# A decoder layer on one core: the two looped engine programs, TensorE's and ScalarE's, laid out straight

### What does this kernel compute?

```python
x = layernorm(x + mamba(x, ...))            # conv, softplus(dt), scan over 64 steps, 16 states, gate
x = layernorm(x + xattn(x, ctx, ctx, ...))  # 16 heads of width 8, softmax
x = layernorm(x + moe(x, ...))              # 8 experts, hidden 512, gelu, top 2

def step(h, inputs):                        # the recurrence of the first part
    dA_t, dBx_t, C_t = inputs
    h = dA_t * h + dBx_t
    return (h, jnp.einsum('ben,bn->be', h, C_t))

h = gelu(einsum('td,ehd->eth', flat, fc1_w) + fc1_b[:, None, :])   # all experts are computed
y = einsum('eth,eoh->eto', h, fc2_w) + fc2_b[:, None, :]
out = einsum('te,eto->to', combine, y)
```

### What does the change do?

`run` lays out all 21 iterations in Python, as the other three engines do, and its argument `eng` goes. Every `at(chunk, per, k)` in TensorE's and ScalarE's programs is then a constant. The order of the operations, the tiles and the semaphores stay.

```diff
-        def run(eng, iteration):
-
-            first, last = max(START.values()), CHUNKS - 2
-            for it in range(min(START.values()), first):
-                iteration(it, it % 2)
-            with eng.Fori(first, last, 2) as it:
-                iteration(it, 0)
-                iteration(it + 1, 1)
-            for it in range(last, CHUNKS + max(START.values())):
+        def run(iteration):
+
+            for it in range(min(START.values()), CHUNKS + max(START.values())):
                 iteration(it, it % 2)
@@ tensor
-            run(pe, iteration)
+            run(iteration)
@@ scalar
-            run(act, iteration)
+            run(iteration)
```

### What did one profiled run look like?

The page is one execution under the profiler, slowest core; times in us unless marked ns, Lnnn a source line. Parts: engine busy times, 40 slices in busy tenths (PEclk is TensorE's granted clock), DMA queues, the critical chain, the costliest instruction groups (busy, mean ns, idle before and its releaser), DMA issues.

```text
span 1745.5 us, 32294 instructions
## 1 busy us (share of the span) xinstructions
PE 1630.7 (93%) x11560; PEld 1216.7 (70%) x11560; DVE 1501.9 (86%) x2288; ACT 1508.9 (86%) x2313; POOL 1270.2 (73%) x711
## 2 busy tenths in 40 slices
PE   6778699999999999999999999999999998999997
PEld 2334467777777777777777777777777776777886
DVE  6999998999989899999989899898989999994321
ACT  5566689999999999999999999999999999986652
POOL 0644688897969788797978889797978979793000
PEclk9989899999999999999999999999999999999999
DMA  4212111121212022121112112121211111110000
GB/s 169 80 55 67 36 50 49 59 65 44 62 45 65 33 62 63 48 67 46 62 31 64 56 61 63 44 62 44 68 31 62 61 50 62 48 50 1 7 1 13
DMA packets 47195, 91.89 MB, mean 53 GB/s; under 512 B 5425, under 2 KB 5425, under 8 KB 46769
## 3 DMA queue, kind: packets, MB, share of 16 engines
q1 hardware_dynamic: 47024, 89.66, 16.1%
HBM read 84.92 MB, written 4.72 MB: 51 GB/s over the span
## 4 chain that ended last, share of the span: by engine, by line
ACT 34%; PE 31%; DVE 17%; issue 13%; POOL 4%; ACTq 1%; DVEq 0%; POOLq 0%
PE y_ps L410 10%; ACT hid L882 6%; ACT decay L873 6%; DVE state L1393 5%; DVE in_ps L1386 5%; ACT L873 4%; ACT L882 4%; PE a_ps L435 3%; DVE du L1443 3%; PE a_ps L559 3%; PE h_ps L398 2%; POOL state L1590 2%; ACT x L888 2%; PE h_ps L400 2%; PE h_ps L399 2%
## 5 line engine op out<-in xcount | busy, mean ns | idle before, releaser
L1590 POOL TENSOR_TENSOR state<-state,c_all 128x1024 f32<-128x1024 f32 x256 | 628.6, 2460 | 235.8 <-DVE state L1393 234.1
L1393 DVE TENSOR_TENSOR_SCAN state<-decay,in_ps 128x1024 f32<-128x1024 f32 x256 | 584.4, 2283 | 26.1 <-ACT decay L873 9.8
L1603 POOL TENSOR_TENSOR ysum<-ysum,state 128x1024 f32<-128x1024 f32 x224 | 538.8, 2406 | 20.8 <-DVE ysum L1412 2.4
L410 PEld LDWEIGHTS y_ps<-w2s,hid 128*128 128x128 f32 x4096 | 492.1, 192 | 56.6 <-issue 31.6
L410 PE MATMUL y_ps<-w2s,hid 128*128 128x128 f32 x4096 | 514.6, 277 | 9.1 <-DVE acc L1377 8.0
L873 ACT ACTIVATE decay<-dt,par 128x504 f32<-128x504 f32 x512 | 336.1, 705 | 13.8 <-DVE state L1393 12.5
L1386 DVE TENSOR_TENSOR in_ps<-b_ps,du 128x1024 f32<-128x1024 f32 x256 | 313.4, 1224 | 32.3 <-PE b_ps L601 29.6
L882 ACT ACTIVATE hid<-h_ps,par 128x512 f32<-128x512 f32 x256 | 176.7, 690 | 79.4 <-PE h_ps L400 77.4
L882 ACT ACTIVATE hid<-f_ps,par 128x512 f32<-128x512 f32 x256 | 176.8, 691 | 5.7 <-PE f_ps L400 4.8
L1377 DVE SCALAR_TENSOR_TENSOR acc<-y_ps,par,acc 128x128 f32<-128x128 f32 x448 | 124.7, 341 | 63.3 <-PE y_ps L410 63.3
L601 PE MATMUL b_ps<-bc,select_r 128*128 128x512 f32 x256 | 141.1, 551 | 30.9 <-DVE in_ps L1386 24.1
(11 more groups left out here) (143 smaller groups left out, 2661.0 us busy)
## 6 DMA issues: line engine op xcount, KB each, us to landing
c_all<-c_rows SPq DMA_DIRECT2D x256, 256.0 KB, 3.2
xt<-x_t SPq DMA_DIRECT2D x16, 256.0 KB, 3.5
ctxs<-ctx_t SPq DMA_DIRECT2D x16, 256.0 KB, 4.1
xtok<-x_tok SPq DMA_DIRECT2D x16, 256.0 KB, 4.2
out<-acc SPq DMA_DIRECT2D x16, 256.0 KB, 3.4
hid<-w SPq DMA_DIRECT2D x1, 2048.0 KB, 9.6
w2s<-w SPq DMA_DIRECT2D x1, 2048.0 KB, 14.0
par<-params SPq DMA_DIRECT2D x1, 1005.5 KB, 4.7
```

The costliest lines, as they stand in the source:

```text
L410: mm = pe.matmul(y_ps[:, t * P:(t + 1) * P], hid[:, u % HID_RING, t * P:(t + 1) * P], w2s[:, u * D:(u + 1) * D], start=j == 0, stop=j == H ...
L1393: dve.tensor_tensor_scan(state_of(S, n).rearrange("p h t -> p (h t)"), decay[:, n % DECAY_RING].rearrange("p h t -> p (h t)"), in_ps[:].re ...
L1590: pool.tensor_tensor(h, h, c_all[:, n % C_RING, :].unsqueeze(1).to_broadcast([P, HALVES, TOK]), ALU.mult).then_inc(prod_done, 1)
L1603: pool.tensor_tensor(ysum[:, q], ysum[:, q], state_of(S, n), ALU.add).then_inc(add_done, 1)
```

### How fast was the old version?

| what | value |
|---|---|
| median of 3 runs | 1749.64 us (1748.86 to 1751.85) |
| profiled execution, its own time | 1747.32 us |
| its span | 1745.5 us |
| PE busy | 1630.7 us (93%) |
| PEld busy | 1216.7 us (70%) |
| ACT busy | 1508.9 us (86%) |
| DVE busy | 1501.9 us (86%) |
| POOL busy | 1270.2 us (73%) |
| instruction fetch, queues q8 and q14 | 1.69 MB and 0.55 MB |
| mean granted TensorE clock | 0.988 of full speed |

### What did the forecast say?

TensorE was taken to set the pace, busy 96.4 to 96.9 us of about 99; four periods falling 1.4 us and five rising 0.5 us net 3.2 us, or 1746.4 us; forecast 1746.0 us, range 1741.5 to 1750.0.

### Faster or slower?

New time over old: 0.9975, so close to no change.

The kernel after took 1745.21 us (median of 10 runs, 1743.97 to 1747.63), the kernel before 1750.14 us beside it (10 runs, 1748.48 to 1753.69). The ratio is 0.9975 with a 95% interval of 0.9966 to 0.9983: 4.4 us faster by the ratio, between 3.0 and 6.0; the two medians stand 4.9 us apart. The profiled execution took 1743.97 us, with a span of 1742.2 us.

What follows compares the result with a forecast made beforehand.

Steps and rivals of the forecast that it cites:

- the straight pace: Time from one iteration's scores to the next in straight code: 99.40 and 99.27 us in the tail, mean 99.33.
- the undisturbed pace: Iteration period without pauses, which the prediction took to be that of the straight tail, mean 99.33 us.
- catching up after a pause: Inside a trip: VectorE and GpSimd catch up while TensorE pauses, so the next period gains; without pauses, five rise 0.5 us.
- The sum: Nine periods inside the loop: four fall by 1.4 us (5.7), five rise by 0.5 us (2.5), net 3.2 us, or 1746.4 us.
- The upper case: Inside the loop, short periods keep 98.83 us: all of 4 x 1.92 = 7.7 us gained, 1741.9 us.
- The forecast's way to a slower kernel: New instructions bring TensorE one 1.0 us pause in each of ten iterations: about 1756 us; chance of slower 0.08.

Runs made afterwards that it cites:

- The two further executions: The kernel before, unchanged, profiled twice more, one execution each, on another chip than the other experiments: 1752.9 and 1751.37 us.

### Why was the prediction right, with one step wrong?

**The main cause of the gain is that TensorE no longer pauses where the loop goes back.** In the profile before, TensorE stood still for 6.6 us at four crossings and ScalarE for 5.0 us, with nothing to wait for; after, both rows are gone. The loop went back in four periods, the crossings, which took 100.68 us in the mean; the periods of the profile after take 99.26, so that is 4 x 1.42 = 5.7 us gained. The five other periods inside the loop rose from 98.84 to 99.26 us, 2.1 us lost, because a wait now holds ScalarE's table load (below); some 3.5 us are left. With TensorE's program alone laid out straight the kernel ran at 0.9965 of the time before, with ScalarE's alone at 1.0013: the gain is TensorE's. The first of these took 1745.25 us, as little as the whole change.

**That the pauses at the crossings are what is gained was read rightly.** The forecast put 1.4 us on each crossing above the straight pace, and the two profiles give 1.42 us. Above the undisturbed pace, which is 98.84 us (next paragraph), a crossing cost 1.84 us, 7.4 us for the four; of these the change gives 0.42 us back in each of the nine periods, 3.8 us. The traffic of the instruction queues supports that the loop's instructions were fetched anew at each trip: the loop's program moved more instruction bytes than the straight one, 1.69 against 1.51 MB on one queue (which falls only when TensorE's program is made straight) and 0.55 against 0.46 MB on the other (only when ScalarE's is). The Trainium skill ("Runtime: NRT & Kernel Launch", Instruction fetch mechanics) says that a taken branch whose target lies outside the two pages of instructions that the engine holds has to fetch the target's page before the engine goes on. The pauses of 1.56 to 2.09 us on TensorE in three profiles of the kernel before agree with that, though no run here shows a fetch ending one, so the cause of the pause itself stays argued.

**The step that failed is the reason given for the straight pace.** The forecast took 99.3 us for the undisturbed pace and explained the 98.83 us periods inside a trip as catching up after a pause. The number held (99.26 us in the mean of the eleven periods from iteration 4 to 15, which span 99.20 to 99.51), the reason didn't: the tail from which the forecast read the number is straight code too, with the same cost in it. The undisturbed pace is 98.84 us: a kernel with both programs straight and two waits in another order runs every period at it, bar one of 99.12. The 0.4 us is a cost that the change adds. ScalarE's gelu has two waits and a table load in front of it; with constant counts the wait for the hidden layer's matmul stands ahead of the load, which is held by 0.71 us at the start of iteration 5 and only then takes its 1.28 us. The looped kernel with the waits exchanged shows the cost in the loop: 99.19 to 99.56 us inside a trip, and 3.0 us slower in all. The assumption behind the miss was that laying out a loop leaves the instructions as they are, but for the loop's own. The profile before already had the evidence, twice. Its first period inside the loop comes ahead of any going back, so there was no pause to catch up from, and took 98.81 us like the rest. And in its straight tail the table load was held by 0.66 and 0.72 us for the matmul, but not inside the loop. Some catching up does exist: with TensorE's program alone straight, a period behind a crossing took 98.53 to 98.60 us, some 0.3 us under the undisturbed pace.

**The sum came out near, on the low side.** Forecast: 3.2 us less by the sum, 3.6 us by the forecast time. The spans of the two profiles differ by 3.3 us: 3.5 us between iterations 4 and 13, 0.2 us behind, less 0.5 us lost ahead of iteration 4, for a reason that no run shows. The timed runs give 4.4 us (3.0 to 6.0). The forecast had one execution of the kernel before, 1747.32 us, below all ten of its timed runs. In two of twelve crossings of three profiles of that kernel the granted clock fell to 1.2 GHz behind the pause, and the period took 102.4 and 102.9 us. From iteration 4 to 13 the three profiles took 896.9, 901.2 and 897.6 us, in the mean 898.6, against 893.4 us after: 5.2 us. The two further executions also had a fall of the clock in the straight tail, 1.0 to 1.2 us longer from iteration 15 to the end, which the change doesn't touch. So the clock can explain the rest; the interval doesn't prove it.

**The upper case was named and is real, but not in this kernel.** The forecast had 1741.9 us if the straight periods kept 98.83 us, and leaned against it. With both programs straight and the two waits exchanged, so that the table load is no longer held, the kernel took 1740.18 us, at 0.9930 of the time before. So the change as made takes the pauses away and adds the held load: about 5 us (1745.21 against 1740.18, in two sets of runs) stay unused.

**The forecast's way to a slower kernel, pauses in TensorE's straight code, didn't occur.** No idle time of TensorE's matmuls is put down to issue in the profile after. The half of the change that made the kernel slower when done alone was ScalarE's, by 2.3 us (0.5 to 4.2).

### What carries over to other kernels?

Here a loop's going back cost the engine that bounds the span a pause of 1.56 to 2.09 us, which the profile shows as idle time without a releaser: look for such rows, multiply by the times the loop goes back, and compare periods with and without. When a loop becomes straight code, compare also the instructions around the waits, since waits for counts in registers and for constants can land on different instructions. Here the wait for the data landed ahead of a table load, which gave up the overlap, and writing that wait first gave it back. When some periods are shorter than others, look for what differs in them before calling it catching up, and see whether one that has nothing to catch up from is short too. And lay out one engine alone: TensorE's half gave all of the gain here.

### What was not expected of the hardware?

- The pause at a crossing sometimes cost clock as well. In the kernel before, a crossing with a pause of 1.75 us kept a granted clock of 1.00 (100.72 us), one with 2.09 us in the same execution fell to 1.2 GHz for some 3 us (102.92 us). The length of the pause alone doesn't decide it: in the kernel before a pause of 1.88 us was followed by a fall and, in another execution, one of 1.98 us was not (102.40 and 100.88 us); with ScalarE's program alone straight, one of 1.89 us was and one of 1.90 us was not (102.28 and 101.34 us).
- A wait ahead of a table load delays the load by as much: 0.71 us idle, then 1.28 us of load, with the gelu 0.02 us behind it.
- The timed runs spread from 1748.48 to 1753.69 us before and from 1743.97 to 1747.63 us with both programs straight (10 runs each). A clock that falls at some crossings and not at others would widen the first, but the straight kernel's spread isn't much smaller, and that the crossings make the difference is not shown.
